# A two-layer graph network kernel: weighted one-hots of the scatter and of the last product made column by column

**Trace summary.** The page is one execution under the profiler, slowest core; times in us unless marked ns, Lnnn a source line. Parts: engine busy times, 40 slices in busy tenths (PEclk is TensorE's granted clock), DMA queues, the critical chain, the costliest instruction groups (busy, mean ns, idle before and its releaser), DMA issues.

```text
span 3959.9 us, 46668 instructions
## 1 busy us (share of the span) xinstructions
PE 2627.5 (66%) x10701; PEld 1902.7 (48%) x10701; DVE 2300.7 (58%) x4513; ACT 1060.1 (27%) x3135; POOL 2609.5 (66%) x2706
## 2 busy tenths in 40 slices
PE   4665665666566665558888888996645655555477
PEld 4454543333343333337777777643434433434355
DVE  6866875656565565646666666686334444444355
ACT  3243322222222222234444444462000000000012
POOL 5666666666666666666666666477667777677764
PEclk7777888777787777779999999998777767677689
DMA  5443343333343333347888888654333333333333
GB/s 148 138 132 105 95 138 134 133 132 133 130 137 131 129 135 134 129 153 243 246 247 246 246 246 247 184 164 138 91 91 93 94 93 91 91 93 93 93 117 97
DMA packets 275049, 565.23 MB, mean 143 GB/s; under 512 B 55599, under 2 KB 121126, under 8 KB 274787
## 3 DMA queue, kind: packets, MB, share of 16 engines
q0 software_dynamic: 119808, 329.02, 26.7%
q1 hardware_dynamic: 146452, 223.99, 18.6%
q10 hardware_dynamic: 8528, 9.30, 0.7%
HBM read 419.19 MB, written 142.88 MB: 142 GB/s over the span
## 4 chain that ended last, share of the span: by engine, by line
PE 36%; another core or an unknown queue 25%; DVE 16%; issue 12%; POOL 5%; ACT 3%; DMA 2%; DVEq 1%; SPq 0%; ACTq 0%; POOLq 0%
PE ps L1145 10%; PE ps L958 9%; PE ps L1215 7%; PE ps L1078 3%; POOL arena L549 3%; DVE arena L2162 2%; ACT arena L735 2%; POOL messages L555 2%; DVE arena L1781 2%; PE ps L1106 2%; PE ps L1178 2%; DVE arena L1762 1%; DVE node_a L2176 1%; DVE arena L2168 1%
## 5 line engine op out<-in xcount | busy, mean ns | idle before, releaser
L555 POOL DMA_INDIRECT messages<-arena x832 | 830.4, 998 | 418.5 <-issue 243.2
L549 POOL DMA_INDIRECT arena<-in_x,arena x832 | 791.6, 951 | 468.4 <-issue 205.9
L625 POOL DMA_INDIRECT arena<-x_table,wh x832 | 844.0, 1014 | 358.7 <-issue 240.4
L1215 PE MATMUL ps<-arena 128*128 x2048 | 596.1, 448 | 407.1 <-issue 214.1
L1215 PEld LDWEIGHTS ps<-arena 128*128 128x128 f32 x2048 | 449.3, 226 | 557.6 <-issue 489.5
L958 PE MATMUL ps<-arena 128*128 128x128 f32 x3328 | 489.6, 309 | 248.6 <-issue 178.0
L958 PEld LDWEIGHTS ps<-arena 128*128 128x128 f32 x3328 | 459.7, 220 | 332.0 <-issue 282.5
L735 ACT ACTIVATE arena<-ps,arena 128x256 f32<-128x256 f32 x832 | 325.2, 481 | 901.1 <-remote 498.8
L1078 PE MATMUL ps<-arena 128*128 128x256 f32 x1664 | 489.3, 447 | 9.6 <-issue 5.3
L2176 DVE TENSOR_TENSOR node_a<-node_a,ps 128x256 f32 x256 | 106.8, 417 | 642.8 <-remote 482.2
L1078 PEld LDWEIGHTS ps<-arena 128*128 128x128 f32 x1664 | 379.2, 230 | 97.1 <-issue 32.9
(11 more groups left out here) (283 smaller groups left out, 3462.9 us busy)
## 6 DMA issues: line engine op xcount, KB each, us to landing
arena<-messages SPq DMA_DIRECT2D x464, 260.0 KB
arena<-in_x SPq DMA_DIRECT2D x304, 128.0 KB, 2.9
gate_rows<-arena SPq DMA_DIRECT2D x49, 384.0 KB
arena<-gate_rows SPq DMA_DIRECT2D x49, 384.0 KB, 3.0
arena<-in_x,arena POOLq DMA_INDIRECT x832
messages<-arena POOLq DMA_INDIRECT x832
arena<-x_table,wh POOLq DMA_INDIRECT x832
arena<-in_x SPq DMA_DIRECT2D x48, 256.0 KB
```

Of the source, the lines that this page charges most:

```text
L549: nc.gpsimd.indirect_dma_start(out=big[:, s, j, 0:D], out_offset=None, in_=x, in_offset=bass.IndirectOffsetOnAxis(ap=ids[:, j:j + 1], axis ...
L555: nc.gpsimd.indirect_dma_start(out=messages, out_offset=bass.IndirectOffsetOnAxis(ap=ids[:, j:j + 1], axis=0), in_=big[:, s, j, :], in_off ...
L625: nc.gpsimd.indirect_dma_start(out=last_rows[:, (g + 1) % LAST_ROWS, j * D:(j + 1) * D], out_offset=None, in_=x1_table, in_offset=bass.Ind ...
L1215: last = nc.tensor.matmul(ps[g % LAST_SUMS][:, 0:D], last_hot[h][:, j, :], last_rows[:, bass.ds(k, 1), j * D:(j + 1) * D].rearrange("p o d ...
```

**Starting point.**

| | before |
|---|---|
| median of 3 runs | 3502.06 us (3494.34 to 3506.95) |
| span of the profiled execution | 3959.9 us |
| PE busy | 2627.5 us (66%) |
| POOL busy | 2609.5 us (66%), 2706 instructions |
| DVE busy | 2300.7 us (58%), 4513 instructions |
| ACT busy | 1060.1 us (27%) |

**Reference program.**

```python
mean = jnp.mean(feat, axis=0); var = jnp.var(feat, axis=0)
h = (feat - mean) * jax.lax.rsqrt(var + EPS) * gamma + beta
feat_in = h @ W_in + b_in
feat_out = h @ W_out + b_out
a_in = jax.ops.segment_sum(feat_in[src] * iw[:, None], dst, num_segments=N)
a_out = jax.ops.segment_sum(feat_out[dst] * ow[:, None], src, num_segments=N)
xi = jnp.concatenate((a_in, a_out), axis=1) @ W_x2i + b_x2i
hh = h @ W_h2h          # gates i, n from xi and hh: h = n + i * (h - n)
x = _layernorm(x + h, axis=-1)
# second layer: columns centred and divided by their deviation
support = segment_sum(edge_weight[:, None] * x_normalised[src], dst)
x = _layernorm(x + support @ weight + bias, axis=-1)
```

**Modification.** In the scatter (`out_hots`) and in the last product (`hot_second`), the two operations of 512 columns, a comparison and a multiplication by the weight, become four operations of 128 columns, each of which compares the numbers 0 to 127 with the place and multiplies by the weight; place and weight are scalars per partition. In the last product the numbers are copied once into a free part of PSUM bank 5 and read there for the groups before `FIRST_END` (207); after that they are read from SBUF, as the bank serves the final transposes. In the scatter they were in PSUM already. The semaphore between comparison and multiplication is gone; in a turn of the last product two columns stand where the comparison stood, and two where the multiplication did.

```diff
+        numbers_last = ps[5][:, D:D + P]
+        NUMBERED = CPG * FIRST_END
...
-                V.tensor_tensor(hot_w[:, h, :, :], numbers.rearrange("p (o n) -> p o n", o=1).broadcast_to([P, CPG, P]),
-                                place[:, bass.ds(g * CPG, CPG)].rearrange("p (c o) -> p c o", o=1).broadcast_to([P, CPG, P]),
-                                ALU.is_equal).then_inc(S["w_chain"], 1)
+                for j in range(CPG):
+                    column = V.tensor_scalar(hot_w[:, h, j, :], numbers, place[:, bass.ds(g * CPG + j, 1)],
+                                             carried[:, bass.ds(g * CPG + j, 1), 1], ALU.is_equal, ALU.mult)
+                column.then_inc(S["w_chain"], 1)
...
-                dve.wait_ge(S["w_chain"], 2 * g + 1)
-                V.tensor_tensor(hot_w[:, h, :, :], hot_w[:, h, :, :], carried[:, bass.ds(g * CPG, CPG), 1:2].broadcast_to([P, CPG, P]),
-                                ALU.mult).then_inc(S["w_chain"], 1)
...
-                dve.wait_ge(S["w_chain"], 2 * g + 2)
+                dve.wait_ge(S["w_chain"], g + 1)
...
-            def hot_second(g):
-
-                V.tensor_tensor(last_hot[g % LAST_HOTS], iota[:, :].rearrange("p (o n) -> p o n", o=1).broadcast_to([P, CPG, P]),
-                                back[:, g * CPG:(g + 1) * CPG, 1:2].broadcast_to([P, CPG, P]), ALU.is_equal).then_inc(S["second_equal"], 1)
-
-            def weigh_second(g):
-
-                dve.wait_ge(S["second_equal"], g + 1)
-                V.tensor_tensor(last_hot[g % LAST_HOTS], last_hot[g % LAST_HOTS], back[:, g * CPG:(g + 1) * CPG, 0:1].broadcast_to([P, CPG, P]),
-                                ALU.mult).then_inc(S["second_hot"], 1)
+            def hot_second(g, columns=range(CPG)):
+
+                for j in columns:
+                    c = g * CPG + j
+                    hot_j = V.tensor_scalar(last_hot[g % LAST_HOTS][:, j, :], numbers_last if c < NUMBERED else iota[:, :],
+                                            back[:, c, 1:2], back[:, c, 0:1], ALU.is_equal, ALU.mult)
+                    if j == CPG - 1:
+                        hot_j.then_inc(S["second_hot"], 1)
...
-                        hot_second(g + LAST_HOTS - 1)
+                        hot_second(g + LAST_HOTS - 1, range(2))
...
-                        weigh_second(g + LAST_HOTS - 1)
+                        hot_second(g + LAST_HOTS - 1, range(2, CPG))
...
+            link(V.tensor_copy(numbers_last, iota[:, :]))
             for g in range(LAST_HOTS - 1):
                 hot_second(g)
-                weigh_second(g)
```

**Effect.** The kernel now needs 1.7% less time.

The changed kernel takes 3440.45 us (3440.02 to 3442.76), the kernel before 3499.82 us (3494.34 to 3506.95) in the same comparison: a ratio of 0.9827 (95% interval 0.9812 to 0.9842), 59 us less.

A forecast was written before the change was run, and what follows sets the result against it. GpSimd's issue of 832 indirect DMAs in each of the scatter and last product was taken as the bound. From 3502 us, 60 us removed and about 5 us lost again gave 3447 us, 8 times in 10 between 3400 and 3498.

The forecast's parts named there:

- The main cause: Scatter and last product: VectorE operations with two tensors in SBUF and GpSimd's indirect DMAs hold each other up, 91 us together.
- GpSimd sets the pace of both stages: Scatter and last product: GpSimd issues 832 indirect DMAs in each, one after another, mostly waiting only for its own issue.
- two thirds of that go: 60 us: Scatter and last product: of the 91 us excess (39 and 52 us), the change removes two thirds, 60 us.
- About 5 us would be lost again in waits for upstream work: GpSimd: about 5 us of the 60 us removed comes back as waits for upstream work.
- VectorE would need 1.1 instead of 1.39 us a group: VectorE: two wide operations, 1.39 us per group, become four of 128 columns, about 1.1 us; mostly off the path.
- GpSimd waits 175 us for upstream work ahead of the scatters and 118 us ahead of the last gathers: GpSimd's idle time: waits for upstream work of 175 us ahead of the scatters and 118 us ahead of the last gathers.
- The way to a slower kernel that the prediction named: Two more VectorE instructions per group lengthen upstream waits by a fifth, 60 us; with half the port gain missing, 3532 us.

**Why the prediction was right.**

Predicted were 3447 us within 3400 to 3498, and measured were 3440.45 us. The cause that carried the sum is the measured one; some of the terms were mis-sized, and one had the wrong sign. That the sum came so close is in part luck.

- **The main cause: GpSimd's indirect DMAs were held up by VectorE operations with both tensors in SBUF. Forecast so, and right.** With both wide operations of the last product kept, at the same 0.69 to 0.70 us each, but fed from PSUM, the kernel took 3472.87 us against 3503.80, 31 us less; with the change in the last product alone it took 3461.08 us, 43 us less; with the whole change 59 us less. In a second profile of the kernel before, whose span of 3502.8 us is near the timed runs, the gathers of the last product that began during such an operation took 1.14 us in the mean and those that began beside none 0.945 us; after the change those that begin during the columns read from PSUM take 0.946 us. In the scatter, those that began during the multiplication took 1.198 us in the mean and those beside nothing 0.959 us; after the change those during the columns took 0.959 us too. There the cause is shown by these rows and not by an experiment of its own.
- The Trainium skill has this rule in "SBUF — State Buffer", section "Who interferes with whom": an operation of VectorE with two SBUF inputs contends with a GpSimd instruction that reads SBUF. With that rule the trace agrees: 1.14 us against 0.945 us beside nothing, and again 0.945 us with one of the inputs in PSUM.
- **GpSimd sets the pace of both stages: right.** Its busy time in the two stages fell by 62.5 us, its wait for ScalarE by 6.4 us, and the span by 64.5 us.
- **The indirect DMAs take 91 us more than those of the first stage would, 39 in the scatter and 52 in the last product, and two thirds of that go: 60 us. The amount was right, its parts were not.** The prediction measured the scatters against the 951 ns of the first gathers. But a scatter beside no VectorE operation takes 959 ns, so that of the 39 us only 24 were there (821.9 us busy, less 832 times 0.959), and 21 us of busy time went. In the last product the excess was 51 us against 0.945 us, and 41 us went. Of 75 us 62.5 went, five sixths and not two thirds. A smaller excess and a larger share of it made up for each other, which is luck. Of the 10 us left in the last product, nearly 9 lie in 32 gathers that began during two other operations with both inputs in SBUF, a subtraction and an addition.
- **About 5 us would be lost again in waits for upstream work: missed.** They became shorter: the wait for ScalarE ahead of the scatters went from 20.1 to 13.7 us.
- **VectorE would need 1.1 instead of 1.39 us a group: missed.** Four columns take 1.37 us in the last product. The duration was taken from an operation of 128 columns on one partition without scalars from SBUF (275 ns); the new one lasts 403 ns. It changed nothing: with a fifth column of 0.41 us in each of 406 groups, the kernel took 3440.90 us.
- **GpSimd waits 175 us for upstream work ahead of the scatters and 118 us ahead of the last gathers: misread.** These waits stood in a profile that was 458 us longer than the timed runs. In one of ordinary length they are 20 and 10 us. The way to a slower kernel that the prediction named, more VectorE instructions making these waits longer, so had little to grow from; with 929 more instructions on VectorE they are 14 and 10 us.

**What to carry to other kernels.**

Where a row of indirect DMAs on GpSimd sets the pace, look at VectorE for what it reads and not only for how long it runs: sort GpSimd's durations by the VectorE operation that runs at their start, and move one input of the operations beside the long ones to PSUM. Here VectorE had time to spare: columns that were shorter, but read from SBUF, gained nothing, while operations of the same length with one input in PSUM gained 31 us. And set the span of a profile beside the timed runs before its waits are read as the kernel's.

**What the runs showed of the hardware.**

- One input in SBUF can be enough. With the numbers of the columns read from SBUF instead of PSUM, a column (`tensor_scalar`) of the scatter took 355 ns instead of 397, and scatters begun during them 1.006 instead of 0.959 us. The Trainium skill says in "SBUF — State Buffer", section "Who interferes with whom", that `tensor_scalar` can enter modes that use both port pairs and then contends with GpSimd; the shorter columns and the longer scatters agree with that, though no record names the mode.
- The two sides do not lose alike. In the second profile of the kernel before, a last gather that came 0.11 us after a multiplication with both inputs in SBUF took 0.45 us longer than the usual 0.95. The 77 scatters that came up to 0.03 us before such a multiplication took their usual 0.959 us, and the multiplication beside them 0.709 us, against 0.686 us for the others.
- A tensor operand in SBUF that comes beside one in PSUM did no harm: 103 scatters begun during the comparison with the numbers in PSUM and the places in SBUF took 0.960 us in the mean, and none over 1.0 us.
